# Two-layer model, 2048 tokens: the last FFN's closing down products token tile by token tile, Wo split in four pieces, the first maxima behind four V tiles

### Which function is being tuned?

```python
# layer 0, attention
q, k, v = x @ Wq, x @ Wk, x @ Wv          # 32 heads of 16 for q and k, 16 of 32 for v
aw = softmax(q k^T / 4 + causal)          # row maxima are needed for this
aw = aw[:, :, 0] - lam * aw[:, :, 1]
attn = rms_normalised(aw @ v) * (1 - LAMBDA_INIT)
x = layernorm(x + attn @ Wo)
x = layernorm(x + experts(x))             # softmax router, top 2 of 8, LoRA
# layer 1
x = layernorm(x + mamba2(x))
gate = silu((x @ w_gate) * s_gate)        # INTER = 2048
up = (x @ w_up) * s_up
x = layernorm(x + ((gate * up) @ w_down) * s_down)
```

### Which lines change?

In `qkv` the score products of the first pair begin behind V tile 3 instead of V tile 1 and are shared out over eleven tiles instead of thirteen. In `attend_out` Wo is split in four row blocks: three before the first tile of A, the fourth after it; the projection waits for each block; GpSimd's split of the gate weights waits for VectorE's split of Wf. In `finish` the down products of the last six steps (58 to 63) are kept back until all gate and up products are made. They then go token tile by token tile, and each tile is scaled, added, normalised and put out when it is complete. The split parts of steps 60 to 63 lie in the row buffers of chunk 2, which are free by then.

```diff
 def qkv
-    SKIP, LAST = 1, TT - 3
+    SKIP, LAST = 3, TT - 3
 def attend_out, GpSimd
-                pool.wait_ge(w_high, 3)
+                pool.wait_ge(w_high, 2)
+                pool.wait_ge(w_low, 1)
                 pool.tensor_tensor(wg[1][:, :], flat(raw_g), wg[0][:, :].bitcast(F32), ALU.subtract).then_inc(w_rest, 1)
 def attend_out, TensorE, project(i)
-                    if i == 0:
-                        pe.wait_ge(w_low, 1)
...
                     for k in range(EK):
+                        if i == 0:
+                            pe.wait_ge(wo_low, k + 1)
 def attend_out, ScalarE
-                weights_high(wo[0][:, :, :], raw_o)
-                weights_high(wf[0][:, :, :], raw_f)
+                def weights_out(k):
+                    act.activation(wo[0][:, k, :], raw_o[:, k, :], ACT.Copy).then_inc(wo_high, 1)
+
+                for k in range(EK - 1):
+                    weights_out(k)
                 for s in range(SLOTS):
                     if s < TT:
                         high_a(s)
+                    if s == 0:
+                        weights_out(EK - 1)
+                        weights_high(wf[0][:, :, :], raw_f)
 def attend_out, VectorE
+                def weights_out(k):
+                    dve.wait_ge(wo_high, k + 1)
+                    dve.tensor_tensor(wo[1][:, k, :], raw_o[:, k, :], wo[0][:, k, :].bitcast(F32), ALU.subtract).then_inc(wo_low, 1)
+
                 scale(0)
-                weights_low(0, wo[1][:, :, :], raw_o, wo[0][:, :, :])
+                for k in range(EK - 1):
+                    weights_out(k)
+                low_a(0)
+                weights_out(EK - 1)
                 for s in range(SLOTS):
                     if s + 1 < TT:
                         scale(s + 1)
-                    if s < TT:
+                    if 0 < s < TT:
                         low_a(s)
 def finish
+    HELD = NT - 6
+        def parts(t):
+            return (fh[:, t % 2, :], fl[:, t % 2, :]) if t < HELD + 2 else (xh[0][:, t - HELD - 2, :], xl[0][:, t - HELD - 2, :])
+
+        def free(engine, t):
+            if t >= HELD + 2:
+                engine.wait_ge(up, FT * (NCH - 1) - 1)
+            elif t >= 2:
+                engine.wait_ge(down, t - 1)
 finish, TensorE
-                    if t:
+                    if 0 < t <= HELD:
                         times_down(t - 1)
-                times_down(NT - 1)
+                for k in range(PER):
+                    at = slice(k * P, (k + 1) * P)
+                    for t in range(HELD, NT):
+                        pe.wait_ge(low, t + 1)
+                        pe.matmul(pd[k][:, :], parts(t)[1][:, at], wd[:, t % FT, :], start=False, stop=False)
+                        mm = pe.matmul(pd[k][:, :], parts(t)[0][:, at], wd[:, t % FT, :], start=False, stop=(t == NT - 1))
+                    mm.then_inc(last_down, 1)
 finish, ScalarE
-                root(NCH - 1, on, o_ready, o_root, NCH)
+                for k in range(PER):
+                    i = PER * (NCH - 1) + k
+                    act.wait_ge(o_ready, NCH + k)
+                    act.activation(on[:, i:i + 1], on[:, i:i + 1], ACT.Sqrt).then_inc(o_root, 1)
 finish, VectorE
-                scale_out(c)
-                for k in range(PER):
-                    add_out(PER * c + k)
-                variance(c, on, omv, o_aggr, o_ready, NCH)
-                inverse(c, on, o_root, o_inv, NCH)
-                for k in range(PER):
-                    norm_out(PER * c + k)
+                def finish_tile(k):
+                    i = PER * c + k
+                    dve.wait_ge(o_root, NCH + k)
+                    dve.reciprocal(on[:, i:i + 1], on[:, i:i + 1]).then_inc(o_inv, 1)
+                    dve.wait_ge(o_inv, NCH + k)
+                    norm_out(i)
+
+                for k in range(PER):
+                    i = PER * c + k
+                    dve.wait_ge(last_down, k + 1)
+                    dve.wait_ge(o_out[k], 16 * c)
+                    dve.tensor_tensor(res[:, k, :], pd[k][:, :], sdn[:, :], ALU.mult).then_inc(scaled, 1)
+                    add_out(i)
+                    dve.wait_ge(o_aggr, i + 1)
+                    dve.tensor_scalar(on[:, i:i + 1], omv[:, i, 1:2], LN_EPS, None, ALU.add).then_inc(o_ready, 1)
+                    if k:
+                        finish_tile(k - 1)
+                finish_tile(PER - 1)
```

More of the change, by code:

```diff
@@ L791, in attend_out @@
         sem = lambda name: g.sem("ao_" + name)
-        w_high, w_low, w_rest = sem("w_high"), sem("w_low"), sem("w_rest")
+        w_high, w_low, w_rest, wo_high, wo_low = (sem(n) for n in ("w_high", "w_low", "w_rest", "wo_high", "wo_low"))
         x_in = [sem(f"x_in{b}") for b in range(2)]
@@ L861, in route @@
                     if i == 0:
-                        pe.wait_ge(w_low, 2)
+                        pe.wait_ge(w_low, 1)
                     if i >= 2:
@@ L874, in first_expert_products @@
                     if n == 0:
-                        pe.wait_ge(w_high, 3)
+                        pe.wait_ge(w_high, 2)
                         pe.wait_ge(w_rest, 1)
@@ L979, in add @@
                     if i == 0:
-                        dve.wait_ge(w_low, 2)
+                        dve.wait_ge(w_low, 1)
                     if i == 2:
@@ L1056, in _ @@
                     if s == 0:
-                        weights_low(1, wf[1][:, :, :], raw_f, wf[0][:, :, :])
+                        weights_low(0, wf[1][:, :, :], raw_f, wf[0][:, :, :])
                     if 0 <= s - 4 < TT:
@@ L2286, in finish @@
         normed, turned, x_high, x_low = sem("normed"), sem("turned"), sem("x_high"), sem("x_low")
-        gate, up, silu, fused, high, low, down = (sem(n) for n in ("gate", "up", "silu", "fused", "high", "low", "down"))
+        gate, up, silu, fused, high, low, down, last_down = (
+            sem(n) for n in ("gate", "up", "silu", "fused", "high", "low", "down", "last_down"))
         scaled, o_added, o_stats, o_aggr, o_ready, o_root, o_inv, o_normed = (
@@ L2451, in _ @@
                     act.wait_ge(fused, t + 1)
-                    if t >= 2:
-                        act.wait_ge(down, t - 1)
-                    act.activation(fh[:, t % 2, :], fz[:, t % 2, :], ACT.Copy).then_inc(high, 1)
+                    free(act, t)
+                    act.activation(parts(t)[0], fz[:, t % 2, :], ACT.Copy).then_inc(high, 1)
                     if t < EK:
@@ L2538, in _ @@
                     dve.wait_ge(high, t + 1)
-                    if t >= 2:
-                        dve.wait_ge(down, t - 1)
-                    dve.tensor_tensor(fl[:, t % 2, :], fz[:, t % 2, :], fh[:, t % 2, :].bitcast(F32), ALU.subtract).then_inc(low, 1)
+                    free(dve, t)
+                    dve.tensor_tensor(parts(t)[1], fz[:, t % 2, :], parts(t)[0].bitcast(F32), ALU.subtract).then_inc(low, 1)
                     if c == 0 and f in (3, 6, 9):
```

### What did one profiled run look like?

How to read it: one execution, slowest core, us unless ns; L and a number is a source line. 1 busy time by engine, 2 the same in 40 slices (tenths; PEclk the granted TensorE clock), 3 DMA queues, 4 the chain that set the end, 5 groups by cost and what they waited for, 6 DMA issues and landing times. The chain is left out here.

```text
span 3494.8 us, 58291 instructions
## 1 busy us (share of the span) xinstructions
PE 3356.3 (96%) x20672; PEld 2369.3 (68%) x20672; DVE 2682.2 (77%) x5227; ACT 2107.7 (60%) x3380; POOL 881.4 (25%) x819
## 2 busy tenths in 40 slices
PE   9899999999999888988999999999999999999998
PEld 7644444444444477766777777777777777778886
DVE  4577777777777485567999989999999899975443
ACT  3156656656666733445777777777777777763332
POOL 0012222222222300002344433443444334430000
PEclk9999999999999999999999999999999999999999
DMA  7333443443442311247666766677667866640100
GB/s 247 79 86 92 110 92 92 110 92 92 110 92 74 124 46 36 77 156 233 233 226 228 253 232 231 226 261 240 227 218 246 280 221 234 230 157 28 37 13 25
DMA packets 264224, 531.43 MB, mean 152 GB/s; under 512 B 32000, under 2 KB 54656, under 8 KB 260736
## 3 DMA queue, kind: packets, MB, share of 16 engines
q1 hardware_dynamic: 263936, 527.71, 47.5%
HBM read 430.60 MB, written 96.47 MB: 151 GB/s over the span
## 5 line engine op out<-in xcount | busy, mean ns | idle before, releaser
L628 ACT ACTIVATE probs<-prob_scores 128x1024 f32<-128x1024 f32 (+3 forms) x640 | 572.4, 896 | 380.5 <-PE prob_scores L560 372.6
L583 PE MATMUL times_v<-probs,VS 128*64 128x256 f32 (+2 forms) x4608 | 612.2, 382 | 17.5 <-ACT outT L662 12.6
L684 DVE TENSOR_REDUCE part_max<-ring 128x1 f32<-128x512 f32 x720 | 463.1, 685 | 112.3 <-PE ring L552 110.8
L49 PE MATMUL bank<-QS,KS 128*128 128x512 f32 x1024 | 452.6, 442 | 13.3 <-ACT sc_xr L1999 6.2
L583 PEld LDWEIGHTS times_v<-probs,VS 128*64 128x64 f32 x4608 | 279.6, 136 | 256.4 <-issue 161.0
L51 PE MATMUL bank<-QS 128*128 128x512 f32 x1024 | 403.4, 394 | 0.0
L50 PE MATMUL bank<-KS,QS 128*128 128x512 f32 x1024 | 401.5, 392 | 0.0
L1850 POOL TENSOR_TENSOR sc_xdd<-sc_xdt,sc_small 128x512 f32<-128x512 f32 x128 | 244.8, 1912 | 565.5 <-DVE sc_xdt L2121 565.5
L2022 ACT ACTIVATE sc_M<-sc_later,sc_small 128x128 f32<-128x128 f32 x1024 | 311.8, 389 | 0.0
L560 PE MATMUL prob_scores<-QS,KS 50*128 50x512 f32 (+3 forms) x1280 | 298.2, 462 | 3.7 <-PEq L142 1.9
L2112 DVE SCALAR_TENSOR_TENSOR masked_scores<-sc_xr,sc_chan,masked_scores 128x512 f32<-128x512 f32 x384 | 290.9, 758 | 13.6
(11 more groups left out here) (374 smaller groups left out, 7159.5 us busy)
## 6 DMA issues: line engine op xcount, KB each, us to landing
sc_later<-scan_acum SPq DMA_DIRECT2D x128, 512.0 KB, 4.7
sc_ce<-scan_expa SPq DMA_DIRECT2D x128, 512.0 KB, 5.3
QS<-scan_W_high SPq DMA_DIRECT2D x252, 256.0 KB, 2.8
KS<-scan_W_low SPq DMA_DIRECT2D x252, 256.0 KB, 3.5
sc_woh<-scan_Wo_high SPq DMA_DIRECT2D x128, 256.0 KB, 4.1
sc_wol<-scan_Wo_low SPq DMA_DIRECT2D x128, 256.0 KB, 4.9
w_raw<-in_Wg SPq DMA_DIRECT2D x64, 256.0 KB, 2.9
scan_W_high<-w_hi SPq DMA_DIRECT2D x64, 256.0 KB, 2.0
```

The lines of the kernel that those rows point to most:

```text
L49: pe.matmul(out, ll, rh, start=start, stop=False)
L583: mm = pe.matmul(po[MV * s:MV * (s + 1), CHUNK - w + n * h:CHUNK - w + (n + 1) * h], VS[p % 2][:, j, :], PT[u % NPT][:, s, n * h:(n + 1) * ...
L628: act.activation(PT[u % NPT][:, :, 0:w], pb[u % 2][:, :, 0:w], ACT.Exp).then_inc(exped, 1)
L684: dve.tensor_reduce(to, slot(n)[:, 0:w], AX.X, ALU.max).then_inc(emptied, 1)
```

### How fast was the old version?

| | |
|---|---|
| time, median of 3 runs | 3499.25 us (3494.03 to 3501.69) |
| profiled execution: time, span | 3496.68 us, 3494.8 us |
| TensorE (PE) busy | 3356.3 us, 96% of the span |
| VectorE (DVE) busy | 2682.2 us, 77% |
| ScalarE (ACT) busy | 2107.7 us, 60% |
| GpSimd (POOL) busy | 881.4 us, 25% |
| first products of maxima, PE | 107.79 us |
| `attend_out` starts | 1223.4 us |
| last down product starts, PE | 3479.94 us |

### What happened to the run time?

Change in run time: -0.31%.

| | before | after |
|---|---|---|
| time, median | 3497.8 us (8 runs) | 3488.22 us (8 runs) |
| profiled execution: time, span | 3496.68, 3494.8 us | 3492.39, 3490.4 us |
| first maxima: first product to last maximum | 53.2 us | 50.7 us |
| `attend_out`: its start to the seventh matmul of tile 2's projection | 16.9 us | 16.0 us |
| `finish`: its start to the end | 378.4 us | 370.3 us |

The ratio of the times is 0.9969 (95% interval 0.996 to 0.9977): the kernel is 8 to 14 us faster. In the two profiles the three stretches that the change touches gain 2.5, 0.9 and 8.1 us, 11.5 us together. The span of the one profiled execution fell by only 4.4 us: attention and the stages between `attend_out` and `finish`, which nobody touched, each ran 3 to 4 us longer in it (attention, from its first score product to the start of `attend_out`, took 1060.3 us against 1056.6 us).

The account below looks back on a forecast made before the run. TensorE is busy for almost all of the span, so time comes out only where its gaps or the end shorten. Gains of 7.2, 6.5 and 0.8 us sum to 14.5 us, giving 3485 us, range 3478 to 3493.

Parts of the forecast that it names:

- the gain at the end: In the last stage, VectorE's tiles overlap TensorE's held down products, leaving about 4.0 us instead of 11.2; gain 7.2 us.
- The feared loss: In `finish`, the last six gate and up products wait, keep their 5.5 us step and take back 7.4 us; held unlikely.
- The split of Wo: In `attend_out`, GpSimd's long subtraction no longer runs against VectorE's; the product starts about 0.4 us earlier; gain 0.8 us.
- the maxima's term: In `qkv`, V tiles 2 and 3 fill TensorE's idle, up to 8 us; 1 to 2 given back; gain 6.5 us.

### Why was the prediction right in its total and wrong in one term?

The prediction gave 3485 us, 14.5 us less than before; measured were 3488.22 us, 9.6 us less by the medians and 8 to 14 us by the interval. The direction and the range hold; one of the three terms was far too large, and the gain at the end, 0.9 us above its forecast, hid a part of that.

The main cause of the gain is the overlap at the end. The prediction said that VectorE would work through three of the last four token tiles, but for one normalisation, while TensorE still makes the held down products, and counted 7.2 us. The last stage took 370.3 us instead of 378.4, a gain of 8.1 us: 7.4 us up to VectorE's last instruction (it ended 367.75 us after the stage's start instead of 375.2 us), and 0.7 us that were not forecast (2.55 us from VectorE's end to the end of the span, 3.2 us before). The likely reason for these, argued and not tested, is the stores: two of the four were still issued in the last 3.2 us of the span, one microsecond apart at most, where before all four were issued within 1.8 us. That 7.4 us came so close to 7.2 is in part luck. VectorE did not stay level, as its tile takes 3.11 us against TensorE's 2.78: it ended 4.6 us behind TensorE's last product and not 4.0. But TensorE's last product also began 0.75 us earlier in the stage (362.79 us after its start, 363.54 us before), which the prediction had taken as unchanged; its wait for the last step's split fell from 0.60 to 0.15 us. With this new last stage alone put into the kernel before, the time fell by 7.7 us. With one step held instead of six, and everything else as changed, the stage went back to 377.5 us and the kernel to 3496.93 us, level with before (ratio 0.9992, interval 0.9983 to 1.0001). So the held products are what makes the overlap, and finishing tile by tile only gives it something to cover.

The feared loss did not come: the prediction named, as the way to no gain, that the gate and up products without down products between them would wait for the Silu and split chain and keep a step of 5.5 us. VectorE's multiplications in these steps stand 3.63 us apart in the timeline after, just the 16 products, and 5.52 us before.

The split of Wo was forecast at 0.8 us, with the first projection 0.4 us earlier. It begins 5.28 us after the start of its stage instead of 5.68 us, and the second tile's begins 10.32 us after it instead of 11.23 us. Of the 3.9 us that VectorE's 544-column subtraction lost beside GpSimd's (4.59 us before, 0.72 us after), little lay on the path: after the change VectorE then waits 3.17 us for the first projection. The Wo part was not run by itself. The Trainium skill, page "SBUF — State Buffer", section "SBUF: two separate sides", says that a VectorE operation with two SBUF inputs and a GpSimd operation that reads SBUF hold their shared port pair as an exclusive lock for a whole instruction. By that rule the old subtraction would end shortly after GpSimd's, and the trace of before agrees: GpSimd's ended at 1232.81 and VectorE's at 1233.39.

The step that failed is the size of the maxima's term. The prediction said that V tiles 2 and 3, moved into the idle time before the query rows arrive, take up to 8 us out of the stretch of the first maxima, that VectorE then becomes the limit, and that 1 to 2 us are given back: 6.5 us. The first half holds: the idle time is filled, the granted clock is 1.00 behind it where it was 0.50 from 107.5 to 114 us in the kernel before, and TensorE's busy time in the stretch fell from 52.2 to 44.7 us. But the stretch fell only from 53.2 to 50.7 us, 2.5 us: 5.0 us are given back as idle time of TensorE. What is left is the clock: the first group of score products with its V tile took 3.56 us instead of 6.39 us, and the rest of the stretch 47.1 us instead of 46.8 us. Even the 2.5 us vary: with the maxima as before, in the run with the new last stage alone, the clock was back at 1.00 about 2 us sooner and the stretch took 51.9 us, only 1.3 us more than after the change. Two V tiles fewer mean eleven groups instead of thirteen, so the groups grow from three score tiles (two products each, one bank for a product) to mostly four. Three tiles fill the ring of six banks. The fourth waits about 1 us in six of the seven groups of four, until VectorE has emptied two banks, with TensorE idle, and the V tile behind it starts that much later; then VectorE runs dry during that V tile. A group of four tiles that waits takes about 5.25 us and one of three 3.75 us: 1.3 us against 1.25 us for each tile, so the pace did not improve at all.

This was shown from both sides. With each V tile made in two halves, so that about two score tiles come at a time, the same work took 46.5 us with TensorE busy throughout, and the kernel 3482.78 us. With VectorE reading only half the columns, 25.3 us of work instead of 43.0 us, the stretch took 46.0 us, so VectorE's work was not the one limit, as the prediction had put it. It compared 43 us of VectorE with the stretch, and left out that TensorE needs almost as much and that a ring of three tiles does not decouple the two when a group holds four.

### What carries over to other kernels?

When the end of a kernel is a serial tail on one engine, hold back enough of another engine's last products, in the order in which the tail wants them, that both take about the same time for each piece; here 12 products of 0.23 us, 2.8 us, against 3.1 us of VectorE. Only one and six held steps were measured, so the best number in between or beyond is open. When a producer alternates between filling a ring and other work, count both engines' own work, and expect the larger of the two only if the ring outlasts each gap. Here, with a ring of three tiles, groups of four gave no better pace than groups of three, and groups of two with half a V tile between them took 4.2 us off the stretch, at the price of 1.9 us more busy time of TensorE; a deeper ring was not tried.

### What did the runs show of the hardware?

- After the 5.52 us idle TensorE had a granted clock of 0.50 (1.2 of 2.4 GHz) from 107.5 to 114 us, and matmuls stood 0.43 us apart instead of 0.23 us; without the idle, the clock was 1.00 in the same place. In another execution of the same early code, behind 5.42 us idle, the clock was back at 1.00 from 112 us on.
- Stages that no change touched differ by 3 to 4 us between executions of these kernels (attention 1056.5 us with the halved V tiles, 1060.3 us in the profile after), as much as two of the three parts of the change together.
- The span ended 2.5 to 2.6 us behind VectorE's last instruction in the five profiles of the new last stage, and 3.2 us behind it before, where four stores were issued within 1.8 us.
